# Tap sums of W on VectorE from a host-transposed W, and a new job order, chain sizes and division of the adds

### What is the reference?

```python
# x: (4, 128, 192, 192) f32; kernel_w: (128 * 7, 128); kernel_b: (128 * 7,)
def conv(x, kernel_w, kernel_b):
    kern = einsum('bchw,fc->bfhw', x, kernel_w) + kernel_b[None, :, None, None]
    kern = kern.reshape(B, O, K, H, W)             # O = 128, K = 7
    return einsum('bchw,bokhw->bohw', x, kern)     # = (sum of x over c) * (sum of kern over k)

def gn(v, G=32, eps=1e-5):                         # groups along the last axis: 6 columns of the image each
    g = v.reshape(B_, H_, W_, G, C_ // G)
    m = mean(g, axis=(1, 2, 4)); s = var(g, axis=(1, 2, 4))
    return ((g - m) / sqrt(s + eps)).reshape(v.shape)

x = x + conv(gn(x), w0, b0)
x = x + conv(gn(x), w1, b1)
```

### Which lines change?

The host transposes both W, so that a tap sum is a reduction along a partition's own elements; VectorE does it with one `tensor_reduce` per layer, and the identity, its making, the 14 turning matmuls and the two copies go. The job order, the chains (10 for 12) and all places are new. One group's square is on VectorE for two. The strings `ADDED_BY` give 11 jobs to the DMA (3 of layer 0, 8 of layer 1) for 10 (all of layer 1). 14 of the adds that VectorE keeps stand behind a later multiply rather than behind their own. GpSimd issues its adds between single broadcasts rather than between pairs.

```diff
-ORDER = "00010110000011010110100010111111"
-CHAIN_SIZES = (1, 2, 2, 3, 3, 3, 2, 5, 3, 3, 2, 3)
-ADD_BY_DMA = (0, 1, 2, 3, 4, 5, 7, 8, 9, 11)
-SQUARE0_ON_DVE = (0, 1)
+ORDER = "00010010001100111010001100111111"
+CHAIN_SIZES = (1, 1, 3, 2, 4, 5, 5, 4, 4, 3)
+ADDED_BY = ("vvvvdvvdvvdvvvvv", "dvdddvvdddvdvvvv")
+SQUARE0_ON_DVE = (0,)
...
-W_ACT_PLACES = {("weights", 0): 0.05, ("weights", 1): 0.35}
...
-STAT_PLACES = (-0.85, 1.05, 4.05, 9.05, 13.05, 18.05, 24.05, 29.05, 37.05, 43.05, 49.05, 54.05)
-W_PE_PLACES = {("warm up", 0): -0.95, ("turn", 0): -0.8, ("rows", 0): -0.7, ("turn", 1): 1.1}
+STAT_PLACES = (-0.96, 1.02, 4.06, 6.04, 11.04, 19.04, 28.04, 35.02, 45.02, 54.02)
+W_PE_PLACES = {('warm up', 0): -0.99, ('rows', 0): 0.02}
...
+OTHER_DVE_PLACES = {('square', 0): -0.98, ('taps', 0): -0.96, ('rows', 0): -0.86, ('biases', 0): -0.8, ('taps', 1):
+    1.6, ('biases', 1): 3.56}
+LATE_ADDS = {(1, 0): 3.02, (6, 0): 13.02, (12, 0): 25.02, (13, 0): 27.02, (19, 1): 40.02, (20, 0): 41.02, (21, 1):
+    44.02, (25, 0): 51.02, (26, 0): 53.02, (28, 0): 57.04, (29, 0): 59.02, (30, 0): 61.02, (30, 1): 62.02, (31, 0):
+    63.02}
+RESIDUAL_PLACES = {3: 19.02, 5: 25.02, 9: 43.02, 11: 53.02, 10: 60.02, 14: 64.02, 17: 78.02, 18: 83.02, 22: 99.02,
+    23: 106.02, 27: 115.02}
...
-            def weights(l):
-
-                act.wait_ge(w_turned, l + 1)
-                nc.scalar.activation(wt[:, l], turned[l], ACT.Copy).then_inc(wt_ready, 1)
...
+            def add_residual(p):
+
+                pool.wait_ge(y_ready, UNITS * (p + 1))
+                pool.dma_start(x_sb[:, jobs[p][1]], y_sb[:, plan.y_users.index(p) % Y_RING],
+                               accum_op=ALU.add).then_inc(residual_added[p], 16)
...
-                for k in range(TAPS):
-                    mm = nc.tensor.matmul(turned[l], w_in[:, l, C * k:C * (k + 1)], ident[:], start=k == 0,
-                                          stop=k == TAPS - 1)
-                mm.then_inc(w_turned, 1)
...
+            def sum_taps(l):
+
+                dve.wait_ge(w_loaded[l], 16)
+                nc.vector.tensor_reduce(wt[:, l], w_in[:, l].rearrange("c (o k) -> c o k", k=TAPS), AX.X,
+                                        ALU.add).then_inc(wt_ready[l], 1)
...
             for p in range(len(jobs)):
                 for a in range(UNITS):
                     multiply(p, a)
-                    other_work(2 * (UNITS * p + a))
-                    if not by_dma(p):
-                        add(p, a)
-                    other_work(2 * (UNITS * p + a) + 1)
+                    other_work(UNITS * p + a)
...
+    for n in ("w0", "w1"):
+
+        shared[n] = np.asarray(shared[n]).reshape(C, TAPS, C).transpose(2, 0, 1).reshape(C, C * TAPS)
```

More of the change, by code:

```diff
@@ L45 @@
-MEAN_SQUARE_PLACES = (-0.9, 0.25, 2.25, 4.25, 7.15, 10.2, 13.25, 15.05, 20.4, 23.25, 26.2, 28.2)
-ROOT_PLACES = (-0.85, 1.05, 2.4, 5.05, 7.3, 10.35, 13.45, 15.15, 20.45, 23.3, 26.3, 28.25)
-W_ACT_PLACES = {("weights", 0): 0.05, ("weights", 1): 0.35}
-S_PLACES = (-0.9, -0.75, 0.05, 2.05, 3.05, 5.05, 7.05, 8.05, 9.1, 11.05, 12.05, 13.1, 15.05, 17.05, 20.05, 22.05,
-    23.05, 24.1, 25.05, 27.05, 28.05, 29.1, 34.05, 36.05, 40.05, 41.05, 42.05, 47.05, 48.05, 50.05, 52.05, 53.05)
-STAT_PLACES = (-0.85, 1.05, 4.05, 9.05, 13.05, 18.05, 24.05, 29.05, 37.05, 43.05, 49.05, 54.05)
@@ L52 @@
-W_PE_PLACES = {("warm up", 0): -0.95, ("turn", 0): -0.8, ("rows", 0): -0.7, ("turn", 1): 1.1}
-STEP_PLACES = ((-0.9, -0.85, -0.8, -0.75, -0.55, -0.45, -0.4, -0.35, -0.3),
[11 rows of a table removed]
[L66 to L71, removed]
+ORDER = "00010010001100111010001100111111"
@@ new lines @@
+CHAIN_SIZES = (1, 1, 3, 2, 4, 5, 5, 4, 4, 3)
+ADDED_BY = ("vvvvdvvdvvdvvvvv", "dvdddvvdddvdvvvv")
+SQUARE0_ON_DVE = (0,)
+ROWS_PLACES = (-0.98, 0.04, 0.1, 1.04, 1.08, 1.14, 3.02, 3.06, 3.12, 4.06, 5.02, 6.06, 7.04, 9.04, 10.02, 10.08,
+    10.14, 13.02, 15.06, 15.1, 15.14, 15.18, 16.04, 17.04, 19.02, 22.02, 23.04, 24.02, 24.08, 27.02, 28.02, 28.06)
+SQUARE_PLACES = (None, 0.02, 0.06, 1.02, 1.06, 1.1, 3.04, 3.08, 4.02, 4.08, 6.02, 10.04, 9.02, 7.02, 9.06, 10.06,
+    15.04, 15.12, 15.08, 10.16, 15.02, 16.02, 18.02, 17.02, 15.16, 10.1, 23.02, 24.06, 24.04, 25.02, 27.04, 28.04)
@@ new lines @@
+MEAN_SQUARE_PLACES = (-0.96, 0.08, 1.12, 3.1, 6.04, 10.12, 15.2, 20.02, 24.1, 28.08)
+ROOT_PLACES = (-0.94, 0.12, 1.16, 4.04, 6.08, 11.02, 15.22, 20.04, 24.12, 28.1)
+S_PLACES = (-0.98, 0.04, 1.04, 3.02, 4.02, 4.08, 5.02, 6.02, 6.06, 7.02, 9.02, 11.02, 13.02, 14.02, 16.02, 18.02,
+    19.02, 22.02, 25.02, 26.02, 27.02, 28.02, 30.02, 32.02, 34.02, 40.02, 41.02, 42.02, 44.02, 49.02, 51.02, 53.02)
+STAT_PLACES = (-0.96, 1.02, 4.06, 6.04, 11.04, 19.04, 28.04, 35.02, 45.02, 54.02)
+W_PE_PLACES = {('warm up', 0): -0.99, ('rows', 0): 0.02}
@@ new lines @@
+STEP_PLACES = ((-0.94, -0.92, -0.9, -0.88, -0.84, -0.82, -0.78, -0.76, -0.74),
[9 rows of a table added]
+OTHER_DVE_PLACES = {('square', 0): -0.98, ('taps', 0): -0.96, ('rows', 0): -0.86, ('biases', 0): -0.8, ('taps', 1):
[5 more added lines that the diff above has]
+    23: 106.02, 27: 115.02}
@@ L73 @@
+STORE_ORDER = (1, 0, 3, 2, 5, 4, 6, 7, 8, 9, 10, 12, 11, 13, 14)
 WARM_UP = (14,)
@@ L84 @@
 UNITS = 2
-IDENT_STEPS = 3 + C // QUADRANT
 STEPS = ("variance", "guarded variance", "inverse", "bias of s", "mean W 1", "second inverse", "correction", "std",
@@ L112, in __init__ @@
         self.first_of_1 = self.chain_of[1, 0]
-        act = dict(W_ACT_PLACES)
+        act = {}
         for p, job in enumerate(self.jobs):
@@ L125, in __init__ @@
         dve.update({("step", n, i): at for n, places in enumerate(STEP_PLACES) for i, at in enumerate(places)})
+        dve.update({("add", p, a): LATE_ADDS.get((p, a), UNITS * p + a + 0.5) for p, job in enumerate(self.jobs)
+                    for a in range(UNITS) if ADDED_BY[job[0]][job[1]] == "v"})
         self.act = self.by_place(act, len(self.jobs))
         self.pe = self.by_place(pe, UNITS * len(self.jobs))
-        self.dve = self.by_place(dve, 2 * UNITS * len(self.jobs))
-        self.pool = self.by_place({("add", g): at for g, at in ADD_PLACES.items()}, UNITS * len(self.jobs))
-        self.turn_at = self.sums_after_turn()
+        self.dve = self.by_place(dve, UNITS * len(self.jobs))
+        self.pool = self.by_place(RESIDUAL_PLACES, C // QUADRANT * len(self.jobs))
+        self.y_users = [p for p, job in enumerate(self.jobs) if ADDED_BY[job[0]][job[1]] != "v"]
     @staticmethod
@@ L142, in by_place @@
         return work
-    def sums_after_turn(self):
-        order = [item for at in sorted(self.pe) for item in self.pe[at]]
-        return next(item[1] for item in order[order.index(("turn", 1)):] if item[0] == "sums")
     @staticmethod
@@ L169, in build @@
     jobs, slot, batches = plan.jobs, plan.slot, plan.batches
-    turn_at = plan.turn_at
     assert ROWS % UNITS == 0 and max(ROW, Z_COLS) <= 512 and ROW * ROWS == Z_COLS * Z_BANKS * UNITS == N
@@ L205, in build @@
         averaging = sb("averaging", [C, C])
-        ident = sb("ident", [C, C])
-        along = sb("along", [C, QUADRANT])
-        across = sb("across", [C, QUADRANT])
         z_ps = ctx.enter_context(nc.psum_tensor("z_ps", [C, Z_RING, Z_BANKS, 512], F32))
@@ L211, in build @@
         stat_ps = ctx.enter_context(nc.psum_tensor("stat_ps", [C, 512], F32))
-        turned = (z_ps[:, Z_RING - 1, 0, 0:C], rows_ps[:, ROW:ROW + C])
         row_ps = (z_ps[:, Z_RING - 1, 1, 0:1], stat_ps[:, ROW_AT:ROW_AT + 1])
@@ L222, in build @@
         b_loaded = [sem(f"b_loaded{l}") for l in range(LAYERS)]
-        y_added = {g: sem(f"y_added{g}") for g in ADD_BY_DMA}
+        residual_added = {p: sem(f"residual_added{p}") for p in plan.y_users}
         stored = sem("stored")
-        ident_ready = sem("ident_ready")
         consts_ready = sem("consts_ready")
@@ L229, in build @@
         b_summed = sem("b_summed")
-        w_turned = sem("w_turned")
-        wt_ready = sem("wt_ready")
+        wt_ready = [sem(f"wt_ready{l}") for l in range(LAYERS)]
         rows_summed = sem("rows_summed")
@@ L261, in step_ps, with added_by, wait_added @@
             return chain_ps[:, names.index(name), at]
-        def by_dma(p):
+        def added_by(p):
             layer, g = jobs[p]
-            return layer == 1 and g in ADD_BY_DMA
+            return ADDED_BY[layer][g]
         def added_count(p, a):
-            return sum(a + 1 if q == p else UNITS for q in range(p + 1) if not by_dma(q))
+            return sum(a + 1 if q == p else UNITS for q in range(p + 1) if added_by(q) == "v")
+        def wait_added(e, p, a=UNITS - 1):
+            if added_by(p) == "v":
+                e.wait_ge(added, added_count(p, a))
+            else:
+                e.wait_ge(residual_added[p], 16)
         def wait_x(e, p):
@@ L276, in wait_x @@
             else:
-                e.wait_ge(added, added_count(slot[0, g], UNITS - 1))
+                wait_added(e, slot[0, g])
         def wait_rows_kept(e, p):
@@ L294, in _ @@
```

(71 more changed lines are left out.)

### What does the profiler show before the change?

How to read it: one execution, slowest core, us unless ns; L and a number is a source line. 1 busy time by engine, 2 the same in 40 slices (tenths; PEclk the granted TensorE clock), 3 DMA queues, 4 the chain that set the end, 5 groups by cost and what they waited for, 6 DMA issues and landing times.

```text
span 114.8 us, 2145 instructions; the slowest of 8 cores (113.1 to 114.8 us)
## 1 busy us (share of the span) xinstructions
PE 102.4 (89%) x582; PEld 61.1 (53%) x582; DVE 100.1 (87%) x247; ACT 74.4 (65%) x195; POOL 67.6 (59%) x144
## 2 busy tenths in 40 slices
PE   4974899999899999999999999999999999988800
PEld 3744485653555556455546753853754555744400
DVE  6051894996999999999999999999999999999991
ACT  4024449999899889798799897576298666430000
POOL 5005104805949999279196699597929859199000
PEclk9999999999999999999999999999999999999975
DMA  2989999999999499653059969596965065978794
GB/s 58 256 246 296 319 300 335 361 326 325 353 301 274 102 207 378 140 124 161 0 111 198 273 252 205 212 289 116 285 132 204 2 128 117 364 149 273 305 358 164
DMA packets 6555, 25.83 MB, mean 225 GB/s; under 512 B 784, under 2 KB 784, under 8 KB 6544
## 3 DMA queue, kind: packets, MB, share of 16 engines
q1 hardware_dynamic: 5040, 19.79, 49.1%
q0 software_dynamic: 1504, 5.91, 26.9%
HBM read 10.36 MB, written 9.44 MB: 172 GB/s over the span
## 4 chain that ended last, share of the span: by engine, by line
DVE 27%; issue 19%; POOL 18%; PE 15%; DMA 12%; ACT 4%; SPq 2%; POOLq 0%; DVEq 0%
POOL s_wide L384 16%; DVE z_ps L579 15%; DMA x_sb<-x 12%; PE z_ps L458 10%; DVE x_sb L587 5%; PE rows_ps L442 4%; DVE y_sb L579 4%; POOL x_sb L390 2%; ACT act_junk L334 2%; SPq L296 1%; ACT s_rows L354 1%; DVE beta L560 1%; SPq L298 1%; DVE var L529 1%; DVE stat_ps L552 0%
## 5 line engine op out<-in xcount | busy, mean ns | idle before, releaser
L384 POOL PARTITION_BROADCAST s_wide<-s_rows x128 | 59.4, 586 | 29.3 <-ACT s_rows L354 26.2
L458 PE MATMUL z_ps<-x_sb,wt 128*128 128x288 f32 x256 | 74.4, 425 | 2.5 <-DVE x_sb L587 1.7
L458 PEld LDWEIGHTS z_ps<-x_sb,wt 128*128 128x128 f32 x256 | 44.9, 190 | 29.3 <-DVE x_sb L587 11.9
L579 DVE SCALAR_TENSOR_TENSOR z_ps<-z_ps,beta,s_wide 128x576 f32<-128x576 f32 x44 | 36.0, 819 | 0.6
L334 ACT ACTIVATE act_junk<-x_sb 128x1152 bf16<-128x1152 f32 x30 | 34.6, 1154 | 2.1 <-DMA x_sb<-x 1.3
L587 DVE TENSOR_TENSOR x_sb<-z_ps,x_sb 128x576 f32<-128x576 f32 x44 | 33.3, 756 | 0.6
L442 PE MATMUL rows_ps<-x_sb,summing 128*32 128x288 f32 x256 | 22.2, 418 | 1.9 <-DMA x_sb<-x 1.8
L326 ACT ACTIVATE s_rows<-rows_ps 128x288 f32<-128x288 f32 x32 | 12.9, 402 | 12.0 <-PE rows_ps L442 11.3
L354 ACT ACTIVATE s_rows<-s_rows,s_bias,inv_var 128x288 f32<-128x288 f32 x32 | 18.3, 618 | 2.9 <-DVE s_bias L535 2.7
L579 DVE SCALAR_TENSOR_TENSOR y_sb<-z_ps,beta,s_wide 128x576 f32<-128x576 f32 x20 | 16.1, 814 | 1.0 <-DVE beta L560 0.7
L390 POOL DMA_DIRECT2D x_sb<-y_sb x10 | 8.9, 891 | 8.1 <-DVE y_sb L579 8.1
(11 more groups left out here) (37 smaller groups left out, 34.3 us busy)
## 6 DMA issues: line engine op xcount, KB each, us to landing
x_sb<-x SPq DMA_DIRECT2D x16, 576.0 KB, 17.7
out<-x_sb SPq DMA_DIRECT2D x15, 576.0 KB, 3.3
x_sb<-y_sb POOLq DMA_DIRECT2D x10, 576.0 KB, 5.2
w_in<-w SPq DMA_DIRECT2D x2, 448.0 KB, 9.5
out<-x_sb SPq DMA_DIRECT2D x2, 288.0 KB, 2.2
b_in<-b POOLq DMA_DIRECT2D x2, 3.5 KB, 8.4
```

The lines of the kernel that those rows point to most:

```text
L384: nc.gpsimd.partition_broadcast(s_wide[:, p % S_RING, ROW * j:ROW * (j + 1)], s_rows[row, p % ROW_RING], channels=C).then_inc(s_spread, 1)
L458: mm = nc.tensor.matmul(z_of(p, a)[:, k], wt[:, layer], unit_of(x_sb[:, g], a)[:, k], start=True, stop=True)
L579: nc.vector.scalar_tensor_tensor(out=to, in0=z, scalar=beta[:, column:column + 1], in1=unit_of(s_wide[:, p % S_RING], a), op0=ALU.add, op1 ...
```

### How long did it take before?

| | before |
|---|---|
| three timed executions | 116.29, 116.68, 117.16 us |
| median | 116.68 us |
| span of the profiled execution, slowest core (its own time is not listed apart) | 114.8 us |
| spans of the 8 cores | 113.1 to 114.8 us |
| granted TensorE clock, mean by core | 0.982 to 0.996 |
| busy: TensorE, VectorE | 102.4, 100.1 us |
| busy: ScalarE, GpSimd | 74.4, 67.6 us |
| x loaded, per block of 576 KB, issue to landing | 17.7 us |
| add by DMA, 576 KB, issue to landing | 5.2 us |

### What was predicted before the run?

TensorE and VectorE were taken as both nearly full through most of the span. Terms -1.4 - 1.5 - 3.2 + 1.1 = -5.0 us, less 0.8 us for waits, gave -4.2 us: 112.5 us, range 109.5 to 115.5.

### Did it help?

New time over old: 1.0141, so slower.

The kernel after takes 118.31 us (median of 4, 117.90 to 118.99) against 116.75 us of the kernel before on the same chip: ratio 1.0141, 95% interval 1.0094 to 1.0189. It is slower by 1.4%; 112.5 us had been forecast. With any of these kernels some executions run slower, with the cores of one die at a lower clock; a ratio is formed from the other executions alone, so that it can differ from the quotient of the medians.

A forecast was written before the change was run, and what follows sets the result against it.

The forecast's parts named there:

- 5.0 us of savings: Whole kernel: start 1.4, adds 1.5 and chains 3.2 us saved, less 1.1 us for the second tap sum.
- the path through the adds by DMA: Adds on VectorE: 21 jobs for 22, with 11 added by DMA, saving 1.5 us.
- the term for waits: Between TensorE and VectorE, both full: 0.8 us taken off the savings, late adds holding a PSUM buffer being part.
- its way to the other side: Larger chains need later statistics, layer 1 of three blocks awaits DMA adds: 118.5 us; slower by over 1%, chance 0.06.
- The rival: VectorE stands 1.5 us before each larger chain (5, 5, 4, 4): 118.5 us; slower by over 1%, chance 0.06.
- Start: Kernel start: products near 9.5 us, first multiply near 12 for 14.23; 1.4 us saved.
- the second tap sum: VectorE's full path after the start: one more sum of W's taps, costing 1.1 us.
- The transposes: TensorE: loses 2 x 1.83 us of transposes of W, so it doesn't become the new limit at once.
- Chains and adds: VectorE: two chains fewer, 18 steps, save about 3.2 us; 21 adds for 22 save 1.5 us.

### Why was the prediction wrong?

The forecast was 112.5 us, from 5.0 us of savings less 0.8 us of waits between the engines; measured was 118.31 us, 1.4% slower. A job below is one layer of one group of x; a chain is a set of consecutive jobs whose statistics VectorE works out together.

The main cause is one add that the change gave to the DMA. Group 4's layer-0 result (job 5) is added by a DMA issued at 34.47 us, while loads of x are still outstanding (the last lands at 42.88), and lands 9.0 us later. Layer 1 of the same group (job 14) is in a chain of five jobs, and its channel sums and square are already next on TensorE and ScalarE: TensorE stands 3.3 us, ScalarE 3.9, VectorE 3.3 and then 2.0 for the chain's statistic, and 8 matmuls behind it run at half clock (3.89 us for 2.21). VectorE goes from 0.8 us ahead of the kernel before to 4.0 behind within two jobs. With the DMA adding a layer-1 job in its stead, the count of adds unchanged, the kernel took 0.978 of the kernel before instead of 1.014.

- **The step that failed** is the path through the adds by DMA, and with it the term for waits. The prediction counted these adds as VectorE's time saved (21 adds for 22, 1.5 us), put 0.8 us for all waits between the engines, and named the dependency of three layer-1 blocks on such adds only in its way to the other side, with 0.06 for it. Measured, VectorE's idle time between its first multiply and its last add grew by 5.7 us, from 4.5 to 10.2. The trace of before could have said more: an add by DMA took up to 9.8 us to land there, only nobody waited, since all ten were of layer 1 and went to the store. The order of the work gave the reader's place too: job 14's channel sums stand among the products of job 8, and TensorE reached them 5.8 us after the add was issued. Of the three layer-0 adds by DMA only this one cost much: TensorE waited 3.3 us for it and 0.4 us for one of the other two.
- **The rival was right in kind, and near in number by luck.** It put 1.5 us of waiting before each of four larger chains and so 118.5 us; the runs show one chain, hit once, for 5.3 us on VectorE, and 118.31 us.
- **Half clock is a consequence of that wait, and a good part of its price.** In the profiled execution one core of eight stood 2.97 us for the landing and kept full clock. From the first multiply of job 8 to that of job 10 it took 9.2 us, where the slowest core, at half clock, took 11.0 and the kernel with the add exchanged took 6.1: about 3.1 us for the late landing and 1.8 us for the clock. Its span was 114.0 us against 115.4 to 116.6 of the other seven and 113.1 to 114.8 of the kernel before. So with the late landing alone the kernel would have been about level with the kernel before; this is an estimate from one core. When the readers of the block were put later, the kernel still took 1.015 of before; VectorE then waited 3.8 us for the chain's statistic, which came at 50.18 us as against 50.46, but the slowest core had lost its clock at the start instead, so that run does not part the two.
- **Start: somewhat better than forecast, and not by the tap sum.** The tap sum on VectorE was sized well (1.06 us forecast, 1.09 measured), and the first multiply came at 12.13 us where about 12 was said. The 1.4 us forecast less the 1.1 us of the second tap sum leave 0.3 us; at job 3, with both tap sums made, the kernel after was 1.1 us ahead. But with the tap sums alone moved and the gap on TensorE filled, the first multiply of the kernel before came at 14.28 us for 14.23: the lead comes from products that stand ahead of the second block's channel sums (they start at 9.59 us for 12.68).
- **The transposes were counted only as 3.7 us that TensorE is rid of; they also kept its clock up.** In the kernel before with nothing but the tap sums changed, the time rose by 2.1%; with 7 constant matmuls where the transposes had been, by 0.8%. In the kernel after itself the profiled execution was at full clock from 10 to 20 us on all eight cores, so this is no large part of its 1.4%; it is in the spread between cores of its variants.
- **Chains and adds: somewhat high in work, too high in time.** The rows of the nine steps of a chain add up to 20.4 us before and 17.4 after, 3.0 us less for 3.2 forecast (16 steps fewer, not 18, as two of the nine run once for each layer in a chain). In all, VectorE's busy time between its first multiply and its last add fell by 2.7 us, where 3.6 had been forecast (1.5 + 3.2 - 1.1). The rest of the 4.4 us by which its whole busy time fell lies outside that stretch. Even with the bad add exchanged and the start kept at full clock, its last add ended only 2.8 us earlier (109.51 against 112.32 us), the span 1.9 us, and the kernel took 0.984. Its idle time in that stretch was then 6.1 us for 4.5, so the 0.8 us taken off for waits were half of what it took; TensorE was busy throughout 40 to 70 us, where VectorE's idle time grew by 2.3 us.
- **The end cost 0.9 us that was not forecast.** Behind VectorE's last add the kernel needed 3.4 us for 2.5. That the late adds release the last stores together is the likely reason: putting those adds back brought the 3.4 to 2.6, gave back 0.3 us on VectorE and changed the time by nothing that could be measured.

The Trainium skill, "DMA: Bandwidth & Descriptors", section "Queues, rings and completion order", says that each DMA engine takes turns between its queues packet by packet. That an add issued while loads of x are outstanding lands late agrees with it (9.0 us, at a DMA share of 1.04 from 30 to 40 us). A full DMA share alone was not enough: in the kernel after the two adds issued before the last load of x had landed took 9.5 and 9.0 us, the nine later ones 4.9 to 6.9, among them two with a share of 1.02 in the 5 us behind their issue that took 5.5 and 5.7. No run took the loads or the other add away, so which transfer held this one up stays open.

### What carries over to other kernels?

Before work is moved from an engine to a DMA, look up who reads the result next, at what place of which in-order engine, and compare the distance with the longest landing in that stretch, not the median. Here that stretch was the one in which the loads of x were still outstanding. A block that goes to a store may land late; one whose group of jobs shares a statistic holds up all of them, and the idle TensorE behind it can lose its clock as well. When early matmuls are taken out, check what keeps TensorE busy until the first data is there, and where two engines are both full, do not count savings on one of them in full: here VectorE's idle time rose with TensorE full.

### What did the runs show of the hardware?

- TensorE's clock at the start of the kernel before hung on 14 small matmuls. With the transposes of W gone TensorE of the slowest core had 0.38 us of work between 8 and 10 us and waited for x until 11.3; the granted clock was 0.50 (1.2 GHz) by 10 us and back at 1.00 by 17. With the transposes it was busy for all of 8 to 10 us, then idle for 1.8 us, and the clock stayed at 1.00 (2.4 GHz). The Trainium skill, "TensorE: Matmul & The Clock Gate", section "Part 1: The HAM clock gate", gives 1.2 and 2.4 GHz as the two levels, the lower one behind idle time; the records of these runs agree, with 0.50 and 1.00.
- Whether a core falls varies between the cores of one execution: seven of eight in the kernel before with the tap sums alone, one of eight in the kernel after with the add exchanged, whose span was 115.5 us with the median core at 112.1. In the middle of the kernel after, seven of eight fell behind idle times of 3.0 to 3.7 us; the eighth had stood 2.97 us and did not, though another fell at 3.0. As the time is that of the slowest core, one is enough.
- A 576 KB add by DMA took 9.0 and 9.5 us to land in the kernel after when it was issued well before the last load of x had landed, and 4.9 to 6.9 us later on; with another layer-1 add in place of one of the two, the other took 10.0 us.
